# A gated attention and mixture-of-experts kernel: score statistics, GpSimd's order and the routing one-hots rearranged

## What was changed

- **Scores.** The reciprocal root for the scale is made on VectorE for the first two batches (two Newton steps, `root_guess` and `newton`), on GpSimd for the others. `attend` is taken apart into `take` and `mask`, run in pairs; `mask` yields the exponent's bias at once (addend scaled by the negated factor, minimum instead of maximum), so the separate small multiplication before each exponent goes away.
- **Statistics.** ScalarE makes them for 4 tiles instead of 6, VectorE for the other 12, at other places of its order.
- **Expert halves.** GpSimd makes the high parts of experts 0 and 1 (before: 0), and its subtractions wait for scores as well as for residuals. The first expert's weights and the mask are loaded earlier.
- **Routing.** One-hots of a group (or half a group) are made by three instructions over 128 x 2048 (or 128 x 1024) 16-bit elements, laid out with the pair number innermost; before, two instructions for each pair of tile and choice, 128 elements each. TensorE's matmuls read them with a stride of 16 elements. `count(0)` and `count(1)` both stand behind the last logits, then `place(0)`, `place(1)`; VectorE locates and makes the one-hots of both groups behind them.
- TensorE gets 10 idle matmuls on zeros (`warm`) after the first batch's scores, and loses 4 before `count(1)`.

```diff
-        LAG = KT + 2
+        LAG = KT + 1
 ...
 # GpSimd
+            split_high(0)
+            pool.wait_ge(s_t1, 2)
+            split_low(pool, 0)
             pool.wait_ge(s_sd, 1)
-            score_scales(0, KT)
-            pool.wait_ge(s_st, 1)
-            score_scales(KT, 2 * KT)
-            ...
+            pool.wait_ge(s_tg, 1)
+            x1_means(0, 2 * KT)
+            split_high(1)
+            pool.wait_ge(s_sc, KT + 1)
+            low_quarter(pool, 1, 0)
+            low_quarter(pool, 1, 1)
+            pool.wait_ge(s_st, 2)
+            score_scales(2 * KT, 3 * KT)
+            pool.wait_ge(s_sd, 2)
+            score_scales(3 * KT, NT)
+            x1_means(2 * KT, NT)
+            pool.wait_ge(s_x1, KT)
+            pool.wait_ge(s_sc, 2 * KT + 1)
+            low_quarter(pool, 1, 2)
+            low_quarter(pool, 1, 3)
 ...
+            pool.iota(lane_rep, [[1, P], [0, 2 * TOP_K * KT]], base=0, channel_multiplier=0,
+                      allow_small_or_imprecise_dtypes=True).then_inc(s_rep, 1)
 ...
 # ScalarE
-                act.wait_ge(s_eb, i + 1)
-                act.activation(prob[b % SOFT_BUFS][:, k, :], prob[b % SOFT_BUFS][:, k, :], ACT.Exp, scale=esc[:, i:i + 1],
-                               bias=ebi[:, i:i + 1], accum_out=esum[:, i:i + 1]).then_inc(s_e, 1)
+                act.wait_ge(s_t2, i + 1)
+                act.activation(prob[b % SOFT_BUFS][:, k, :], prob[b % SOFT_BUFS][:, k, :], ACT.Exp, scale=-1.0,
+                               bias=sbias[:, i:i + 1], accum_out=esum[:, i:i + 1]).then_inc(s_e, 1)
 ...
 # TensorE
             for i in range(NT - KT - LAG, NT):
 ...
                 turn(i)
                 route(i - 1)
-                if i == NT - 5:
-                    count(0)
             route(NT - 1)
+            count(0)
+            count(1)
             place(0)
-            warm(bank[3], 4)
-            count(1)
 ...
 # VectorE
+            def mask(b, k):
+
+                i = KT * b + k
+                s = prob[b % SOFT_BUFS][:, k, :]
+                dve.wait_ge(s_mk, i + 1)
                 dve.wait_ge(s_t1, i + 1)
-                dve.tensor_tensor_reduce(s, s, ps_mask[i % 2][:, :], 1.0, -3e38, ALU.add, ALU.max,
-                                         smax[:, i:i + 1]).then_inc(s_t2, 1)
-                dve.wait_ge(s_t2, i + 1)
-                dve.wait_ge(s_esc, min(b, 2) + 1)
-                dve.tensor_tensor(ebi[:, i:i + 1], smax[:, i:i + 1], nesc[:, i:i + 1], ALU.mult).then_inc(s_eb, 1)
+                dve.tensor_tensor_reduce(s, s, ps_mask[i % 2][:, :], nesc[:, i:i + 1], 3e38, ALU.add, ALU.min,
+                                         sbias[:, i:i + 1]).then_inc(s_t2, 1)
 ...
-            def onehots(i):
-
-                for c in range(TOP_K):
-                    dve.tensor_scalar(onehot(0, i, c), lane_row[:, :], lane_of[:, i, c:c + 1], None, ALU.is_equal)
-                    last = dve.tensor_scalar(onehot(1, i, c), lane_row[:, :], column_of[:, i, c:c + 1],
-                                             token1[:, i:i + 1], ALU.is_equal, ALU.mult)
-                last.then_inc(s_oh, 1)
+            def onehots(g, a, z):
+
+                n = slice((a - GROUPS[g][0]) * TOP_K, (z - GROUPS[g][0]) * TOP_K)
+                full = [P, P, (z - a) * TOP_K]
+
+                def of_pairs(t):
+                    return bcast(t[:, a:z, :].rearrange("p i c -> p (i c)").unsqueeze(1), full)
+
+                columns = onehots_of(1, g)[:, :, n]
+                at = step(dve.tensor_tensor(columns, lane_rep[:, :, n], of_pairs(column_of), ALU.is_equal))
+                dve.tensor_tensor(onehots_of(0, g)[:, :, n], lane_rep[:, :, n], of_pairs(lane_of), ALU.is_equal)
+                need(at)
+                dve.tensor_tensor(columns, columns, of_pairs(token1), ALU.mult).then_inc(s_oh, 1)
 ...
             top2(KT, 2 * KT)
             dve.wait_ge(s_bconst, 1)
             choose(*GROUPS[0])
-
-            low_quarter(dve, 4, 0)
-            low_quarter(dve, 4, 1)
-            locate(0)
-            for i in range(*GROUPS[0]):
-                onehots(i)
+            coefficients(B - 1)
+            for k in range(KT):
+                residual(B - 1, k)
             top2(2 * KT, 3 * KT)
             top2(3 * KT, NT - 1)
             top2(NT - 1, NT)
             choose(*GROUPS[1])
-            low_quarter(dve, 4, 2)
-            low_quarter(dve, 4, 3)
+
+            split_low(dve, 4)
+            dve.wait_ge(s_rank, 2)
+            locate(0)
+            dve.wait_ge(s_rep, 1)
+            onehots(0, *GROUPS[0])
```

More of the change, by code:

```diff
@@ L322, in _, with load_wi @@
             x0 = x[0].rearrange("(k p) d -> p k d", p=P)
+            def load_wi(e):
+                for w, wi in enumerate((wi_0, wi_1)):
+                    sp.dma_start(wi_sb[:, e, :, w * M:(w + 1) * M], wi[e].rearrange("(c p) m -> p c m", p=P))\
+                      .then_inc(s_wi[e], 16)
             sp.dma_start(wqk[:, 0, :], wq).then_inc(s_wqk, 16)
@@ L329, in _ @@
                           .then_inc(s_x[i], 16)
-                    sp.dma_start(m8[:, :, :], mask_st.rearrange("(k p) t -> p k t", p=P)).then_inc(s_m8, 16)
+                        if i == 0:
+                            sp.dma_start(m8[:, :, :], mask_st.rearrange("(k p) t -> p k t", p=P)).then_inc(s_m8, 16)
                 else:
                     sp.dma_start(x_sb[b], x[b].rearrange("(k p) d -> p k d", p=P)).then_inc(s_x[b + 1], 16)
[L333 to L336, removed]
+                if b == 1:
+                    load_wi(0)
+            for e in range(1, E):
+                load_wi(e)
             def store(b):
@@ L438, in _ @@
-            last.then_inc(s_hi[0], 1)
-            pool.wait_ge(s_sd, 2)
[L440 to L455, removed]
+                pool.tensor_scalar(nesc[:, a:z], guess[:, 0, a:z], -scale, None, ALU.mult).then_inc(s_esc, 1)
@@ new lines, in x1_means, with split_high @@
+            def x1_means(a, z):
+                for c, by in enumerate((-1.0, -root)):
+                    last = pool.tensor_scalar(mean2[:, c, a:z], mv[:, 0, a:z, 0], mean_add[:, 0:1], by, ALU.add, ALU.mult)
+                last.then_inc(s_m2, 1)
+            def split_high(e):
+                pool.wait_ge(s_wi[e], 32)
+                for c in range(DC):
+                    last = pool.tensor_copy(wi_hi[:, e, c, :], wi_sb[:, e, c, :])
+                last.then_inc(s_hi[e], 1)
+            split_high(0)
@@ L458, in _ @@
+            pool.wait_ge(s_x1, 2 * KT)
+            pool.wait_ge(s_sc, 3 * KT + 1)
+            low_quarter(pool, 2, 2)
+            low_quarter(pool, 2, 3)
+            pool.wait_ge(s_x1, 2 * KT + 2)
+            pool.wait_ge(s_sc, 3 * KT + 3)
+            low_quarter(pool, 3, 0)
+            low_quarter(pool, 3, 1)
+            pool.wait_ge(s_x1, 3 * KT)
+            low_quarter(pool, 3, 2)
+            low_quarter(pool, 3, 3)
             pool.wait_ge(s_sq, NT)
@@ L547, in mean_first, with negated_means, variance_first @@
                     .then_inc(s_am, 1)
[L549 to L553, removed]
+            def negated_means(tiles, n):
+                at = n * len(tiles)
+                act.wait_ge(s_am, at + len(tiles))
+                link(act.activation(mean_s[:, at:at + len(tiles)], mv[:, 0, tiles[0]:tiles[-1] + 1, 0], ACT.Copy, scale=-root))
+            def variance_first(i, at):
+                return act.activation(scrap[1][:, i % KT, :], x_sb[i // KT][:, i % KT, :], ACT.Square, scale=root,
+                                      bias=mean_s[:, at:at + 1], accum_out=mv[:, 0, i, 1:2])
             def variance(i):
@@ L609, in _ @@
                 mean_first(i)
-            for b in range(B - 1):
+            exp(0, 0)
+            negated_means(ACT_FIRST, 0)
+            variance_first(ACT_FIRST[0], 0)
+            exp(0, 1)
+            variance_first(ACT_FIRST[1], 1).then_inc(s_st, 1)
+            query_out(1)
+            key_out(1)
+            exp(0, 2)
+            exp(0, 3)
+            context_out(2)
+            exp(1, 0)
+            act.wait_ge(s_x[3], 16)
+            for i in ACT_THEN:
+                mean_first(i)
@@ new lines, in _ @@
+            query_out(2)
+            negated_means(ACT_THEN, 1)
+            act.wait_ge(s_st, 1)
+            variance_first(ACT_THEN[0], 2)
+            variance_first(ACT_THEN[1], 3).then_inc(s_st, 1)
+            exp(1, 1)
+            key_out(2)
+            turned(0)
+            variance(0)
+            split_hi(2, 0)
+            exp(1, 2)
+            turned(1)
+            variance(1)
+            split_hi(2, 1)
+            exp(1, 3)
+            context_out(3)
+            turned(2)
@@ L611, in _ @@
+            variance(2)
+            for b in range(2, B):
                 for k in range(KT):
-                    i = KT * b + k
                     exp(b, k)
[L614 to L632, removed]
@@ L648, in _ @@
[L648 to L655, removed]
+                    if b == 2 and k == 0:
+                        query_out(3)
```

(145 more changed lines are left out.)

98 lines of the change are left out of this document (40 added, 58 removed).

## The computation

```python
# attention: softmax of scores that are multiplied, element by element, by the layernorm of x
qp = ctx @ Wq.T + bq;  kp = ctx @ Wk.T + bk                    # ctx: (4, 512, 128)
scores = (qp @ kp.T) * 128 ** -0.5 * layernorm(x)              # (4, 512, 512)
x = x + tanh(g_xattn) * softmax(where(mask, -inf, scores))
# mixture of experts on the layernorm of the new x
logits = layernorm(x) @ w_gate                                 # (2048, 8)
top_logits, top_idx = top_k(logits, 2);  weights = softmax(top_logits)
# each token's row goes through both its experts: (silu(x @ wi_0[e]) * (x @ wi_1[e])) @ wo[e]
x = x + tanh(g_ffn) * sum_over_2_experts(weights * expert(layernorm(x)))
```

## Baseline

| | |
|---|---|
| time, median of 3 | 310.9 us |
| time of the profiled execution | 313.15 us |
| its span, first to last instruction | 311.4 us |
| mean granted TensorE clock | 0.924 |
| PE busy | 276.7 us (89%) |
| DVE busy | 210.4 us (68%) |
| ACT busy | 180.7 us (58%) |
| POOL busy | 152.2 us (49%) |
| chain that ended last | PE 73%, DVE 12%, ACT 5%, issue 4%, DMA 3% |

### Its profile

One profiled execution on the slowest core, in us unless ns is written; L12 is line 12 of the kernel. 1 busy time (PEld: TensorE's weight loads), 2 busy tenths in 40 slices (PEclk: granted clock), 3 DMA queues, 4 the chain that ended last, 5 costly groups with the idle time before them and its releaser, 6 DMA issues.

```text
span 311.4 us, 5537 instructions
## 1 busy us (share of the span) xinstructions
PE 276.7 (89%) x1334; PEld 202.8 (65%) x1334; DVE 210.4 (68%) x575; ACT 180.7 (58%) x398; POOL 152.2 (49%) x198
## 2 busy tenths in 40 slices
PE   6676998999964769999999999999999999999970
PEld 3231353577851248888888888888888888888740
DVE  0668499899868885667676676766767667676520
ACT  2597774996692244646556465564655646646530
POOL 8507895450060540654655647455464555643442
PEclk9996597996857699999999999999999999999995
DMA  5999986395992251555464675644745654665310
GB/s 174 358 364 348 347 282 256 128 296 195 321 386 53 71 135 37 84 119 100 82 134 68 130 128 82 129 84 92 121 90 108 97 109 79 109 126 68 40 25 0
DMA packets 31824, 46.37 MB, mean 149 GB/s; under 512 B 5869, under 2 KB 16881, under 8 KB 31793
## 3 DMA queue, kind: packets, MB, share of 16 engines
q0 software_dynamic: 9008, 19.32, 34.0%
q1 hardware_dynamic: 19760, 26.54, 25.3%
q10 hardware_dynamic: 3024, 0.15, 0.5%
HBM read 28.62 MB, written 19.21 MB: 154 GB/s over the span
## 4 chain that ended last, share of the span: by engine, by line
PE 73%; DVE 12%; ACT 5%; issue 4%; DMA 3%; POOLq 1%; SPq 1%; DVEq 0%; ACTq 0%
PE bank L941 34%; PE bank L967 17%; PE bank L922 5%; PE bank L792 4%; DMA region<-in_mask_SxS_bk_dram 3%; PE bank L951 3%; PE bank L832 3%; DVE wi_lo L307 2%; DVE region L1112 2%; DVE wo_sb L1059 2%; PE bank L819 1%; DVE region L1111 1%; PE bank L802 1%; PE bank L755 1%; ACT before_hi L541 1%
## 5 line engine op out<-in xcount | busy, mean ns | idle before, releaser
L487 POOL DMA_INDIRECT out_dram<-y_sb,slot_row x39 | 63.3, 1623 | 83.7 <-ACT y_sb L719 57.9
L1263 DVE TENSOR_TENSOR wo_lo<-wo_sb,wo_hi 128x512 fp32r<-128x512 f32 x76 | 49.2, 689 | 44.5 <-ACT wo_hi L704 44.3
L704 ACT ACTIVATE wo_hi<-wo_sb 128x512 fp32r x76 | 43.8, 623 | 48.7 <-PE bank L967 38.7
L479 POOL DMA_INDIRECT xg<-normed_rows,slot_row x39 | 41.0, 1050 | 25.5 <-DVE slot_row L1205 10.8
L941 PE MATMUL bank<-wi_hi,xgT_hi 128*128 x156 | 45.7, 414 | 0.9 <-ACT xgT_hi L687 0.9
L941 PE MATMUL bank<-wi_lo,xgT_hi 128*128 x156 | 42.8, 396 | 0.0
L941 PE MATMUL bank<-wi_hi,xgT_lo 128*128 x156 | 42.5, 393 | 0.0
L694 ACT ACTIVATE gate<-bank 128x256 f32<-128x256 f32 x39 | 15.0, 384 | 39.8 <-PE bank L941 39.8
L941 PEld LDWEIGHTS bank<-wi_lo,xgT_hi 128*128 128x128 f32 x156 | 29.4, 188 | 6.9
L941 PEld LDWEIGHTS bank<-wi_hi,xgT_lo 128*128 128x128 f32 x156 | 29.2, 188 | 6.9
L941 PEld LDWEIGHTS bank<-wi_hi,xgT_hi 128*128 128x128 f32 x156 | 26.5, 189 | 4.8 <-issue 1.3
(11 more groups left out here) (160 smaller groups left out, 467.7 us busy)
## 6 DMA issues: line engine op xcount, KB each, us to landing
wi_sb<-in_L_ffn_wi_dram SPq DMA_DIRECT2D x16, 512.0 KB, 9.3
normed_rows<-wo_sb SPq DMA_DIRECT2D x4, 1024.0 KB, 4.2
out_dram<-wo_sb SPq DMA_DIRECT2D x4, 1024.0 KB, 8.0
wo_sb<-in_L_ffn_wo_dram SPq DMA_DIRECT2D x8, 512.0 KB, 8.5
wo_sb<-in_x_dram SPq DMA_DIRECT2D x3, 1024.0 KB, 10.6
before_hi<-in_ctx_dram SPq DMA_DIRECT2D x4, 256.0 KB, 9.9
wo_sb<-in_x_dram SPq DMA_DIRECT2D x2, 512.0 KB, 7.2
xg<-normed_rows,slot_row POOLq DMA_INDIRECT x39, 4.2
```

Source lines behind the costliest of these rows:

```text
L479: pool.indirect_dma_start(xg[:, q, :], None, rows, bass.IndirectOffsetOnAxis(ap=slot_row[:, j:j + 1], axis=0)).then_inc(s_g[q], 16)
L487: pool.indirect_dma_start(out, bass.IndirectOffsetOnAxis(ap=slot_row[:, j:j + 1], axis=0), y_sb[:, j % 2, :], None, bounds_check=tokens - ...
L704: act.activation(wo_hi[:, c, :], wo_sb[:, bass.ds(e, 1), c, :].rearrange("p a d -> p (a d)"), ACT.Copy).then_inc(s_woh, 1)
L1263: dve.tensor_tensor(wo_lo[:, c, :], wo_sb[:, bass.ds(e, 1), c, :].rearrange("p a d -> p (a d)"), wo_hi[:, c, :], ALU.subtract).then_inc(s_ ...
```

## Forecast, written ahead of the run

TensorE's expert tiles run back to back from about 116 us, so the time moves with the slot numbers, ready at 103.6 us. 310.9 - 14 + 4 = 300.9, plus a little for new waits: 302 us, range 296.5 to 309.

## Timing with the edit

Change in run time: +1.7%.

The changed kernel takes 317.53 us (median of 4; 314.68 to 318.64), the kernel before 311.14 us (median of 4 beside it): a ratio of 1.0167, with a 95% interval of 1.0118 to 1.0217. It is slower. On a second occasion, side by side on one chip, it was 315.85 us (6 executions) against 310.16 us (11), a ratio of 1.0193 (1.0119 to 1.0266). The profiled execution of the changed kernel took 318.64 us, its span is 316.5 us. The ratios leave out executions that ran slow at a lower clock than the others of the same kernel, and the medians do not, so the ratios are not quotients of the medians.

What follows compares the result with a forecast made beforehand.

Steps and rivals of the forecast that it cites:

- 3.9 of queue: Between the last tiles on TensorE: 2.3 us of warming and 1.6 us of ranking no longer spent there.
- 3.2 of waiting for VectorE: At the last logits: they no longer wait 3.2 us for VectorE, which is busy with one-hots.
- Last residuals 6 to 9 us earlier: Stages before the last tiles: residuals of the last batch expected some 6 to 9 us earlier.
- faster scales: In the scores: the change makes the score scales on VectorE; no separate size given.
- a GpSimd that no longer holds up VectorE: Two residual adds take 3.5 us instead of about 1.4 while GpSimd subtracts; the change holds GpSimd back.
- The earlier fifth score: In the scores: the fifth score matmul waits 4.6 us for ScalarE, which the change gives less to do.
- Last logits near 76 us: End of the last tiles: last logits end near 76 us instead of 90.4, about 14 us earlier.
- The tail: From last logits to slot numbers: 17.2 us instead of 13.2, a loss of 4.
- the stride: In the tail: 0.5 us added for strided reads.
- The loop: TensorE's 39 expert tiles, back to back from about 116 us: the change leaves them alone.
- The rival I named: Batched one-hots at f32 rate (6.4 us more), last logits near 84 us, slots at 107.6 us, kernel 315 us; slower 0.10.

## Review

### Why the prediction was wrong

The prediction was 302 us, range 296.5 to 309, and "faster" at 0.86. The kernel came out at 317.53 us, 1.7% slower than before.

**The main cause of the outcome** is the first routing group's work moved behind the last logits. The old kernel with this part alone moved took 315.93 us, 1.0203 of its own time (1.0117 to 1.029), as much as the whole change. Two things in it cost.

The first is TensorE's clock. The idle matmuls and the ranking that stood between the last tiles were not only 3.9 us of queue: behind them the granted clock rose from about 0.5 to 1.00. With them gone, TensorE ran at 0.50 from 74 to 88 us, 14.0 of 14 us busy, with a tile every 2.45 us instead of 1.28. So from the last residual to the last logits only 3.2 us were won, where I had counted on 7.1 (3.9 of queue and 3.2 of waiting for VectorE). Nine idle matmuls in the same place, nothing else touched, brought the clock back and the last logits to 86.5 us from 88.2, for 3.9 us spent; in time no gain could be shown. The changed kernel with only the five idle matmuls and that ranking put back went from 315.85 to 312.80 us on one chip, where the kernel before took 310.16. That is 3.05 us of 5.7 by the medians and about 2.3 us by the ratios (1.0193 and 1.0120, with intervals that overlap). It is not the clock alone: of the 3.3 us by which the slot numbers come earlier there, 2.1 are the last logits and 1.2 the ranking that is done by then.

The second is VectorE's work for the first group, its location and one-hots, behind the logits: 4.6 us by the trace. With this ahead again as well (313.87 us) nothing more came back in time, for a later first gather and a stretch at the low clock took their place.

Point by point:

- **"Last residuals 6 to 9 us earlier": the step that failed first.** They ended 0.9 us later (76.9 for 76.0 us). I had counted on less work for ScalarE, faster scales and a GpSimd that no longer holds up VectorE. By the trace TensorE sets the pace there: from 51 to 70 us it is busy 18.85 of 19 us at a clock of 0.98, with a tile every 2.87 us, and from 38 to 51 us it runs at 0.51, where the kernel before had 0.89. The earlier fifth score did arrive, but behind it stood an engine that was full or slow. Two further kernels, with the same code up to the last tiles, support this: one with five idle matmuls put between the last tiles, one with the ranking and the one-hots put back. In their executions the clock was back between 46 and 48 us instead of near 52, and the last residual ended at 74.8 and 74.7 us; in the seven other profiles of this code it ended at 76.6 to 78.1 us. No run took the first stages apart. The last mask addition ended 2.3 us earlier (71.95, then 69.63 us); then the second top-2 search, the choice and the coefficients, put ahead of the four residuals, took 3.3 us (70.87 to 74.16 us).
- **"Last logits near 76 us": missed by 12 us.** They ended at 88.2. I took the idle matmuls and the ranking as pure queue time and priced the last tiles at the pace they had behind them. At that pace, 1.28 us a tile, they would have been cheap; without the idle matmuls and the ranking a tile took 2.45 us. The wait for VectorE's one-hots did go away.
- **The tail: I forecast 17.2 us, it is 18.6.** The first group's location and one-hots cost 4.6 us there (92.53 to 97.12), as said (1 and 3.7). The batched instructions took 1.23 us at 2048 elements and 0.67 at 1024, as said; by the Trainium skill (VectorE: DVE Perf Modes, "The perf-mode tier table") it is 1224 ns for 2048 bf16 elements, and the trace, on f16, agrees. The term that was mis-sized is the stride: I allowed 0.5 us. Sixteen placing matmuls went from 1.87 to 4.0 us, so TensorE worked 8.2 us in a row (97.35 to 105.6 us) and VectorE, ahead of it, waited 1.1 and 2.0 us. From the second group's first one-hot to its last placing it took 7.1 us, against 6.9 before: the whole saving of the batch was gone.
- **The loop: left alone by the change, but not by the clock.** Its first full turn took 6.4 us instead of 4.9. This came in three of the ten profiles that were taken besides that of the kernel before: this one, the one with nine idle matmuls, and that of the old kernel with the one part moved. It did not come in the second profile of the changed kernel itself (4.9 us there, span 314.7 us); what decides it stays open.
- **The rival I named**, 315 us by one-hots at the f32 rate and late exponents, was not what happened: the one-hots were fast, and the last logits were late by TensorE's clock. That its 315 us lies near the measured time is luck.

What stays open: with the ranking and the one-hots both back, the kernel is still 1.0126 of before. There the gathers wait for the extra columns, which GpSimd makes late because VectorE's batched instructions hold it up for 3.9 us. That is on the chain of waits; no run took it away, so its size in time is not shown. The strided placing matmuls, twice 4.0 us instead of 1.9, are in it too, and no run removed their stride without slowing VectorE. So part of the loss is not in the moved work, and how it divides is not shown. That the first stages give nothing was read from traces only.

### What to carry to other kernels

Before idle matmuls, or small work that sits among them, are taken out of TensorE's queue, look at the granted clock ahead of and behind them: at 0.5 with TensorE fully busy on narrow matmuls, they may pay for themselves. A layout that halves one engine's time has to be priced at its reader too, here at double for 32 matmuls that stood right on the path. And where a stage is to be shortened, find the second-latest input of what follows it first: with slot numbers 4.6 to 5.0 us earlier nothing could be measured, as the first gather waited another 2.7 to 3.0 us for the extra columns, and a stretch at the low clock followed.

### What the runs showed of the hardware

- Granted clock and busy share are different things. TensorE was busy 14.0 of 14 us and stayed at 0.50, on 128x128 f32 transposes and f32 matmuls of 8 columns. Behind five bf16 matmuls of 512 columns (2.3 us) it stayed there, behind nine (3.9 us) it stood at 1.00, and behind five with 18 small bf16 matmuls after them (3.6 us), begun at the same 73.8 us as the five alone, it was 0.98 over the next 5 us.
- A stride of 32 bytes made 16 f16 matmuls of 128 columns take 4.00 us instead of 1.86 us at the same clock. By the Trainium skill (SBUF — State Buffer, "Door 1: The DMA port swizzle", its note on cachelines) SBUF works in lines of 16 bytes, and an access that goes to a new line each time pays a penalty; the two runs agree.
- A two-input VectorE instruction on 2048 f16 elements took 9.3 to 9.5 us when it wrote with a stride of 256 bytes, 1.2 us when it wrote densely.
- While VectorE ran two-input SBUF instructions back to back, a GpSimd instruction on 16 columns took 3.83 and 3.89 us instead of 0.20 to 0.22. By the Trainium skill (SBUF — State Buffer, "Who interferes with whom") such a VectorE instruction contends with one of GpSimd that reads SBUF; the traces agree, and show that it can last over six instructions.
- Executions of one and the same kernel on one chip spread with the clock: the kernel before took 307.22 us at a mean clock of 0.939 and 311.63 at 0.929.
